# Running the linear attention and the expert layers inside the bias attention, through three shared PSUM banks

### What does this kernel compute?

```python
x = x + attn_a0(layernorm(x))   # 16 heads of 8, learned bias by distance, softmax   ("a_", bias attention)
x = x + ffn0(layernorm(x))      # top-1 of 8 experts, layernorm inside, gelu          ("f_", items of round 1)
x = x + attn_b0(layernorm(x))   # causal linear attention: relu features, cumulative  ("b_", linear attention)
x = x + ffn0(layernorm(x))      # the same experts again                              ("f_", items of round 2)
x = x + attn_a1(layernorm(x))   # relative attention, distances clipped at 128        ("r_")
x = x + ffn1(layernorm(x))      # shared and routed gated experts, top 2 of 8         ("g_")
x = x + attn_b1(layernorm(x))   # causal softmax attention, 16 heads of 64            ("c_")
x = x + ffn1(layernorm(x))                                                          # ("g_")

def attn_a0(x):                 # x [32, 256, 128] float32
    q, k, v = heads(x @ Wq + bq), heads(x @ Wk + bk), heads(x @ Wv + bv)
    attn = softmax(q @ k.T / sqrt(8) + rel_emb[:, i - j + 255], axis=-1)
    return merge(attn @ v)

def attn_b0(x):
    q, k, v = split(x @ qkv_w.T + qkv_b)
    q, k = relu(q) + 1e-6, relu(k) + 1e-6
    num = q . cumsum(k v^T);  den = max(q . cumsum(k), 1e-6)
    return (num / den) @ out_w.T + out_b

def ffn0(x):                    # picks one expert per token by argmax(x @ Wg.T)
    xhat = layernorm(x)
    y = sum over e of (top1 == e) * (gelu((xhat * s_e + b_e) @ W1_e + b1_e) @ W2_e + b2_e)
```

### Which lines change?

A class `Lane` hands out PSUM banks to short jobs in one fixed order: one semaphore counts the jobs that PE has filled, one per bank counts those that an engine has drained. A plan lists which jobs run at which of the 16 steps of which bias attention batch (slots 0 to 3), in 13 steps between (slot 4) and in the relative attention's batches (slots 5 to 8). In slots 0 to 3 the jobs share banks 5, 6 and 7. Linear attention batch 0 and expert item 1 are in slot 2, batch 1 with items 2 and 3 in slot 3, batch 2 with items 4 and 5 in slot 4, batch 3 with item 6 in slot 5, item 7 in slot 6. The expert items are taken singly, in a new order over the two rounds, and their choice of expert is made per item. The output of the bias attention now uses one bank instead of two, and its final transposes and divisions go by tile. The linear attention masks one bank at a time (128x512) where it masked two, and its weights come in the order it needs from the host, so their reordering on the chip is gone. The probability copies of a bias attention batch stay split by even and odd heads between DVE and ACT, and each follows its transpose by one step.

```diff
+class Lane:
+
+
+    def __init__(self, nc, banks, jobs):
+        self.nc, self.banks, self.jobs = nc, banks, jobs
+        self.filled = nc.alloc_semaphore("lane_filled")
+        self.drained = {k: nc.alloc_semaphore(f"lane_drained{k}") for k in sorted({k for _, k in jobs})}
+        self.place, self.on, self.turn = {}, {}, {}
+        turns = {k: 0 for k in self.drained}
+        for i, (key, k) in enumerate(jobs):
+            assert key not in self.place, key
+            turns[k] += 1
+            self.place[key], self.on[key], self.turn[key] = i + 1, k, turns[k]
+
+    def bank(self, *key):
+        return self.banks[:, self.on[key]]
+
+    def claim(self, *key):
+
+        if self.turn[key] > 1:
+            self.nc.tensor.wait_ge(self.drained[self.on[key]], self.turn[key] - 1)
+
+    def await_filled(self, engine, *key):
+        engine.wait_ge(self.filled, self.place[key])
+
+    def drain(self, instruction, *key):
+        instruction.then_inc(self.drained[self.on[key]], 1)
+
+    def await_drained(self, engine, *key):
+        engine.wait_ge(self.drained[self.on[key]], self.turn[key])
+
...
-    def dve_batch(n, side=nothing):
+    def dve_batch(n, side):
         for s in range(NH):
             if n == 0 and (s + 2) % GH == 0 and s + 2 < NH:
                 dve.wait_ge(bias_neg, (s + 2) // GH + 1)
@@ -450,55 +506,40 @@
                 maxima(n, s + 2)
             elif n < last:
                 maxima(n + 1, s + 2 - NH)
-            if s % 2:
+            if s and s - 1 in dve_copies(n):
                 dve_copy_pt(n, s - 1)
+            if s == 0 and later(n) and NH - 1 in dve_copies(n - 1):
+                dve_copy_pt(n - 1, NH - 1)
             if s == 2 and n + 2 < B:
                 norm(n + 2)
-            if s == 4 and later(n):
-                divide(n - 1)
-            if s == 5 and later(n):
-                add_result(n - 1)
-            if s in (6, 7) and later(n):
-                up["take_moments"](n - 1, s - 6)
-            if s == 12 and n < last:
-                copy_v(n + 1)
             side(s)
-        side(NH)
...
-    def pe_batch(n, side=nothing):
+    def pe_batch(n, side):
         for s in range(NH):
             if s + 3 < NH:
                 scores(n, s + 3)
             elif n < last:
                 scores(n + 1, s + 3 - NH)
-            transpose_p(n, s)
             if s == 1 and later(n):
                 values(n - 1, NG - 1)
-            if s == 3 and later(n):
-                transpose_out(n - 1)
-            if s == 5 and n + 2 < B:
-                transpose_x(n + 2)
-            if s == 7 and n + 2 < B:
-                project_qk(n + 2)
-            if s == 11 and n < last:
-                project_v(n + 1)
+            side(s)
+            transpose_p(n, s)
             if s in (5, 9, 13):
                 values(n, (s - 5) // 4)
-            side(s)
-        side(NH)
-
...
+    def scores(n, t, quad):
+
+        u, here, rows = n % 2, slice(t * P, (t + 1) * P), slice(quad * VW, (quad + 1) * VW)
+        if t == 0 and quad == 0:
+            pe.wait_ge(qk_sb, n + 1)
+        lane.claim("b_s", n, t, quad)
+        pe.matmul(lane.bank("b_s", n, t, quad), k_all[rows, u, here], qz[rows, u, :, here], start=True, stop=True,
+                  tile_position=(quad * VW, 0)).then_inc(lane.filled, 1)
+
+    def mask(n, t, quad):
+        half, b = divmod(quad, 2)
+        lane.await_filled(dve, "b_s", n, t, quad)
         if later(n):
-            dve.wait_ge(av_done, (n - 1) * NG + 2 * half + 2)
-        two = slice(2 * half, 2 * half + 2)
-        dve.tensor_tensor(am[:, half, t].rearrange("p b m q -> p (b m) q"), ps_s[:, two].rearrange("p b (m q) -> p (b m) q", q=P),
-                          every_block, ALU.mult).then_inc(m_done, 1)
-
-    def divide(n):
-        outs = ps_f.rearrange("p t (h v) -> p (t h) v", v=VW)
+            lane.await_filled(dve, "b_o", n - 1, half)
+        lane.drain(dve.tensor_tensor(am[:, half, t, b], lane.bank("b_s", n, t, quad).rearrange("p (m q) -> p m q", q=P), every_query, ALU.mult),
+                   "b_s", n, t, quad)
+
...
+def plan_jobs():
+
+
+
+
+
+    items = ((1, 0), (1, 1), (2, 0), (1, 2), (2, 1), (1, 3), (2, 2), (2, 3))
+    first, second = ([items.index((r, n)) for n in range(4)] for r in (1, 2))
+    b_scores = lambda n, k: [("b_s", n, k // 2, k % 2 * 2), ("b_s", n, k // 2, k % 2 * 2 + 1)]
+    steps = {
+        (0, 5): [("a_xt", 2)], (0, 7): [("a_qk", 2)], (0, 11): [("a_v", 1)], (0, 12): [("f_fold",)],
+
+        (1, 3): [("a_out", 0, 0), ("a_out", 0, 1)], (1, 5): [("a_xt", 3)], (1, 6): [("a_qk", 3)], (1, 7): [("f_xt", 0)],
+        (1, 8): [("f_logit", 0)], (1, 9): [("f_h", 0)], (1, 10): [("f_pick", 0)], (1, 11): [("f_mask", 0), ("a_v", 2)],
+        (1, 12): [("f_y", 0)], (1, 15): [("b_xt", 0)],
+
+        (2, 0): [("b_qk", 0)], (2, 1): [("b_v", 0)], (2, 2): [("b_state", 0)], (2, 3): [("a_out", 1, 0), ("a_out", 1, 1)],
+        (2, 4): b_scores(0, 0), (2, 5): b_scores(0, 1), (2, 6): b_scores(0, 2), (2, 7): b_scores(0, 3) + [("f_xt", 1)],
+        (2, 8): [("b_o", 0, 0), ("f_logit", 1)], (2, 9): [("b_o", 0, 1), ("f_h", 1)], (2, 10): [("b_out", 0, 0), ("f_pick", 1)],
+        (2, 11): [("b_out", 0, 1), ("f_mask", 1)], (2, 12): [("b_at", 0), ("f_y", 1)], (2, 13): [("b_y", 0), ("a_v", 3)],
+        (2, 15): [("b_xt", 1)],
+
+        (3, 0): [("b_qk", 1)], (3, 1): [("b_v", 1)], (3, 2): [("b_state", 1), ("f_xt", 2)], (3, 3): [("a_out", 2, 0), ("a_out", 2, 1)],
+        (3, 4): b_scores(1, 0) + [("f_logit", 2)], (3, 5): b_scores(1, 1), (3, 6): b_scores(1, 2) + [("f_pick", 2)],
+        (3, 7): b_scores(1, 3) + [("f_xt", 3)], (3, 8): [("b_o", 1, 0), ("f_logit", 3)], (3, 9): [("b_o", 1, 1), ("f_h", 2), ("f_h", 3)],
+        (3, 10): [("b_out", 1, 0), ("b_out", 1, 1), ("f_pick", 3)], (3, 11): [("b_at", 1), ("f_mask", 2)],
+        (3, 12): [("b_y", 1), ("f_mask", 3)], (3, 13): [("f_y", 2), ("f_y", 3)],
+
+        (4, 0): [("b_xt", 2)], (4, 1): [("b_qk", 2)], (4, 2): [("a_out", 3, 0), ("a_out", 3, 1), ("b_v", 2)],
+        (4, 3): [("b_state", 2), ("f_xt", 4), ("r_xt", 0)], (4, 4): b_scores(2, 0) + [("f_logit", 4)], (4, 5): b_scores(2, 1) + [("f_pick", 4)],
+        (4, 6): b_scores(2, 2) + [("r_qk", 0)], (4, 7): b_scores(2, 3) + [("r_v", 0), ("f_xt", 5)],
+        (4, 8): [("b_o", 2, 0), ("f_logit", 5), ("f_h", 4)], (4, 9): [("b_o", 2, 1), ("f_h", 5), ("f_mask", 4)],
+        (4, 10): [("b_out", 2, 0), ("b_out", 2, 1), ("f_pick", 5)], (4, 11): [("b_at", 2), ("f_y", 4), ("f_mask", 5)],
+        (4, 12): [("b_y", 2), ("f_y", 5), ("r_xt", 1)],
+
+        (5, 0): [("r_qk", 1), ("b_xt", 3)], (5, 1): [("f_xt", 6)], (5, 2): [("b_qk", 3), ("f_logit", 6)], (5, 3): [("b_v", 3)],
+        (5, 4): [("b_state", 3), ("f_h", 6)], (5, 5): [("f_pick", 6)], (5, 6): b_scores(3, 0), (5, 7): b_scores(3, 1),
+        (5, 8): b_scores(3, 2), (5, 9): b_scores(3, 3), (5, 10): [("b_o", 3, 0), ("f_mask", 6)], (5, 11): [("b_o", 3, 1), ("f_y", 6)],
+        (5, 12): [("b_out", 3, 0), ("b_out", 3, 1)], (5, 13): [("b_at", 3), ("r_v", 1)], (5, 14): [("b_y", 3)],
+
+        (6, 0): [("f_xt", 7)], (6, 1): [("r_xt", 2)], (6, 3): [("r_qk", 2), ("f_logit", 7)], (6, 5): [("f_h", 7)],
+        (6, 7): [("f_pick", 7)], (6, 8): [("f_mask", 7)], (6, 9): [("f_y", 7)], (6, 13): [("r_v", 2)],
+
+        (7, 1): [("r_xt", 3)], (7, 3): [("r_qk", 3)], (7, 13): [("r_v", 3)],
+    }
+    for n in range(4):
+        steps[5 + n, 16] = [("r_o", n, 0), ("r_o", n, 1)]
+        after = ((9, 0), (9, 1), (9, 2)) if n == 3 else ((6 + n, 2), (6 + n, 4), (6 + n, 6))
+        for at, jobs in zip(after, ([("r_out", n, 0), ("r_out", n, 1)], [("r_at", n)], [("r_y", n)])):
+            steps[at] = jobs + steps.get(at, [])
+    order = [(("a_xt", 0), 5), (("a_qk", 0), 6), (("a_v", 0), 7), (("a_xt", 1), 5), (("a_qk", 1), 6)]
+    turn = {}
+    for at in sorted(steps):
+        free = (5, 6, 7) if at < (4, 3) else (5, 6, 7, 0, 1, 2, 3, 4) if at < (5, 0) else (6, 7) if at < (8, 16) else None
+        for key in steps[at]:
+            if free:
+                turn[free] = turn.get(free, -1) + 1
+                order.append((key, free[turn[free] % len(free)]))
+            else:
+                order.append((key, 7 if key in (("r_o", 3, 1), ("r_out", 3, 1)) else 6))
+    return steps, order, [n for _, n in items], first, second
+
+
...
+        def dve_copies(n):
+            return range(0, NH, 2)
...
+        def jobs_of(engine_jobs, slot):
+
+
+            def side(s):
+                for key in steps.get((slot, s), ()):
+                    if key[0] in engine_jobs:
+                        engine_jobs[key[0]](*key[1:])
+            return side
+
+
...
+            side_of = functools.partial(jobs_of, a["dve_jobs"] | f["dve_jobs"] | b["dve_jobs"] | r["dve_jobs"])
+
+            a["dve_start"]()
             for n in range(B):
-                a["dve_batch"](n, in_a_first if n == 0 else whole_pair(f_pair, 0, in_a) if n == last else nothing)
+                a["dve_batch"](n, side_of(n))
```

(123 more changed lines are left out.)

1386 lines of the change are left out of this document (520 added, 866 removed).

### Where does the old version spend its time?

One profiled execution on the slowest core, in us unless ns is written; L12 is line 12 of the kernel. 1 busy time (PEld: TensorE's weight loads), 2 busy tenths in 40 slices (PEclk: granted clock), 3 DMA queues, 4 the chain that ended last, 5 costly groups with the idle time before them and its releaser, 6 DMA issues.

```text
span 607.4 us, 12153 instructions; the slowest of 8 cores (603.4 to 607.4 us)
## 1 busy us (share of the span) xinstructions
PE 506.1 (83%) x4072; PEld 373.7 (62%) x4072; DVE 375.6 (62%) x1285; ACT 311.3 (51%) x892; POOL 249.8 (41%) x476
## 2 busy tenths in 40 slices
PE   0278999769878859999999997899787999998884
PEld 0155667555555647878878785467454868785562
DVE  7579999648765463645545458357655466656566
ACT  1068999822122217465556554336455666766423
POOL 7464330157542362725083001613255363545334
PEclk9999999897898869999999999899987999998978
DMA  7554030011000040802030000000000000000000
GB/s 193 112 168 87 14 46 1 2 49 48 1 2 3 1 52 15 177 25 40 1 54 2 1 2 1 1 0 2 1 2 2 0 2 2 2 2 1 1 18 17
DMA packets 22380, 17.44 MB, mean 29 GB/s; under 512 B 3488, under 2 KB 20912, under 8 KB 21808
## 3 DMA queue, kind: packets, MB, share of 16 engines
q1 hardware_dynamic: 22320, 16.68, 13.0%
HBM read 9.86 MB, written 0.52 MB: 17 GB/s over the span
## 4 chain that ended last, share of the span: by engine, by line
PE 61%; DVE 17%; ACT 8%; issue 6%; POOL 5%; SPq 1%; DMA 1%; ACTq 0%; POOLq 0%; DVEq 0%
PE banks L1526 8%; PE banks L1544 4%; PE banks L2245 4%; PE banks L2275 3%; PE banks L1534 3%; PE banks L2228 3%; PE banks L1762 3%; PE banks L520 3%; PE banks L2287 2%; PE banks L1561 2%; PE banks L2254 2%; PE banks L685 2%; PE banks L2231 2%; PE banks L533 2%; PE banks L1045 2%
## 5 line engine op out<-in xcount | busy, mean ns | idle before, releaser
L2008 POOL TENSOR_SCALAR r_pt<-r_pt,c_share 128x128 f32<-128x128 f32 (+1 forms) x128 | 52.8, 425 | 87.3 <-DVE c_share L2130 87.0
L1312 ACT ACTIVATE r_prob<-banks,r_nmax 128x256 f32<-128x256 f32 x128 | 51.6, 485 | 54.1 <-DVE r_nmax L1417 54.1
L1417 DVE TENSOR_REDUCE r_nmax<-banks 128x2 f32<-128x512 f32 x64 | 41.2, 685 | 47.3 <-PE banks L1534 44.1
L317 ACT ACTIVATE a_prob<-a_sc,a_nmax 128x256 f32<-128x256 f32 x128 | 55.8, 504 | 19.2 <-DVE a_nmax L403 19.2
L1526 PE MATMUL banks<-r_kt,r_spread 128*128 128x256 f32 x256 | 61.4, 383 | 0.0
L113 POOL TENSOR_SCALAR root<-moments 128x2 f32<-128x2 f32 x32 | 6.1, 191 | 130.1 <-DVE moments L146 119.5
L2042 ACT ACTIVATE r_pt<-r_pt,c_nmax 128x128 f32<-128x128 f32 (+1 forms) x128 | 56.6, 449 | 0.0
L403 DVE CUSTOM_DVE_ANT_0 a_sc<-banks,a_bias 128x256 f32<-128x256 f32 x128 | 48.1, 418 | 7.7 <-PE banks L510 7.3
L2121 DVE CUSTOM_DVE_ANT_0 r_pt<-banks,c_mask 128x128 f32<-128x128 f32 (+1 forms) x128 | 37.9, 352 | 21.3 <-PE banks L2245 20.4
L1526 PEld LDWEIGHTS banks<-r_kt,r_spread 128*128 128x128 f32 x256 | 46.9, 193 | 5.5
L520 PE MATMUL banks<-ident,a_prob 128*128 128x128 f32 x256 | 39.8, 280 | 7.6 <-ACT a_prob L317 3.1
(11 more groups left out here) (271 smaller groups left out, 1198.3 us busy)
## 6 DMA issues: line engine op xcount, KB each, us to landing
a_bias<-in_a_bias SPq DMA_DIRECT2D x4, 1024.0 KB, 8.2
a_stack<-a_parts SPq DMA_DIRECT2D x48, 64.0 KB
r_stack<-r_parts SPq DMA_DIRECT2D x48, 64.0 KB
x_stream<-in_x SPq DMA_DIRECT2D x4, 128.0 KB, 2.6
g_w<-in_g_w SPq DMA_DIRECT2D x1, 512.0 KB, 4.4
c_wq<-in_c_wq SPq DMA_DIRECT2D x1, 512.0 KB, 7.0
c_wk<-in_c_wk SPq DMA_DIRECT2D x1, 512.0 KB, 7.8
c_wv<-in_c_wv SPq DMA_DIRECT2D x1, 512.0 KB, 8.0
```

Of the source, the lines that this page charges most:

```text
L317: ins = act.activation(prob[:, at, qt, :], sc[:, at, qt, :], ACT.Exp, bias=nmax[:, at, qt:qt + 1], scale=-1.0)
L1312: ins = act.activation(prob[:, s % 4, i, :], ps_s[:, s % 4, i * SEQ:(i + 1) * SEQ], ACT.Exp, bias=nmax[:, s % 4, i:i + 1], scale=-1.0)
L1417: dve.tensor_reduce(nmax[:, s % 4, :], ps_s[:, s % 4].rearrange("p (i k) -> p i k", i=2), AX.X, ALU.min).then_inc(m_done, 1)
L2008: ins = pool.tensor_scalar(prob[:, at, span], prob[:, at, span], 0.0, share[:, at, t:t + 1], ALU.add, ALU.mult)
```

### How long did it take before?

| what | value |
|---|---|
| time, median of 3 | 611.61 us (610.97 to 611.68) |
| profiled execution | 609.27 us |
| span of its slowest core | 607.4 us (cores 603.4 to 607.4) |
| granted TensorE clock of the cores | 0.934 to 0.948 |
| PE busy in the span | 506.1 us (83%) |
| DVE busy | 375.6 us (62%) |
| ACT busy | 311.3 us (51%) |
| POOL busy | 249.8 us (41%) |

### What was predicted before the run?

It took DVE to limit the bias attention, a chain of hand-overs the stretch between, and PE the relative attention; 18 - 60 + 18 = -24 us gave about 588, predicted as 589 us, range 573 to 605.

### What happened to the run time?

Change in run time: +6.5%.

The changed kernel is slower: the ratio of its time to that of the kernel before is 1.0645, 95% interval 1.0568 to 1.0721. With 611.6 us before, that is 651 us, 39 us more.

The account below looks back on a forecast made before the run.

Parts of the forecast that it names:

- the bias attention with jobs inside lasts 116 us: Bias attention: 26 us more DVE work, 107 us in all; at 0.92 busy it lasts 116 us, 18 more than before.
- the rest of the gain is work at a low clock: Whole kernel: PE waits removed by overlap are short (L674, 5.1 us); other gain is ACT and DVE idleness and low-clock work.
- what stays between takes 40 us instead of 100.5: Stretch between bias and relative attention: about 40 us for 26 us of DVE work, still a chain; minus 60 us.
- the relative attention gets 18 us: Relative attention, bound by PE: one linear batch (11 us) and about 7 us of expert matmuls; plus 18 us.
- The strongest way to the other side: Bias attention: some 50 small jobs each hold up scores and copies 1 us; about 614 us; chance of slower 0.12.

### Why was the prediction wrong?

It forecast 589 us (573 to 605), faster. The kernel takes 6.4% longer than before, some 651 us against 611.6.

**The main cause of the measured slowdown** is what the new places of the small jobs do to in-order queues. The largest loss: in the relative attention DVE's add of the result to the residual stream (both inputs in SBUF) now falls into GpSimd's 8.9 us pass over r_spread, and takes 6.9 and 8.5 us instead of 0.43; DVE's next probability copy, and PE behind it, wait for that. With the add moved six steps later in two batches, the kernel gained 15.7 us (ratio 1.0388 instead of 1.0645) and every such add took 0.42 to 0.44 us. Second: PE stands still for 8.4 us in the second bias batch, since GpSimd's queue had a wait for another batch ahead of the root for the first expert item; with the two exchanged the kernel gained 10.0 us. With both together it took 625.3 us. Third: ACT changes its table twelve times in these stages instead of four; with the changes gone on top the kernel took 612.7 us, 10 to 13 us less. The kernel before pays for four such loads too; if all weigh the same, the eight new ones are some 7 to 8 us, an estimate. The three together are then some 33 us of the 39.

By place, the slowdown is the relative attention, 175.3 us instead of 139.2, with nothing gained ahead of it: it starts at 228.7 us in both kernels. Of those 36.1 us the held adds are 15.5; the rest goes with the batch and the items moved there (PE got 16 to 18 us of work by them), and was not isolated. The forecast had counted on getting it back ahead of that stage, where the overlap's gain went into the second and third loss and into the new form of the jobs.

**That the bias attention with jobs inside lasts 116 us, with DVE at 0.92 busy as its limit: this step failed.** It lasted 147 us by the medians of the cores (31 to 178.3). The DVE work was forecast well (26 us more; 24 measured), the limit was not. PE's own sum was never made: it was busy for 85.0 of 98.3 us before; with 11 us for a linear batch and some 4 for an item, estimates of the kind that the forecast itself made for the relative attention, two of each give 115 us, more than DVE's 107. The measured PE work was larger still, 121 to 123 us in 31 to 180 us on the eight cores: the linear attention's score matmuls ran two side by side instead of four (1.19 us for a group of two where a group of four took 1.14), and part of them at a clock of 0.50 (2.08 us for such a group of two). In the third and fourth batch PE was busy for 39.1 of 44 and 40.6 of 45.5 us on the slowest core, DVE for 27.6 and 33.7. The second batch grew by 16 us, 8.4 of them one wait. How the rest of the growth divides was not isolated.

**That the rest of the gain is work at a low clock: this pointed the wrong way.** The low clock stayed with the linear attention and came into the third and fourth batch, which had run at 1.00 and 0.92; on the slowest core they now ran at 0.81 and 0.89, on the others at 0.96 to 1.00 and 0.85 to 0.92. With that attention's score matmuls taken over 128 rows instead of 32 the granted clock in 150 to 165 us was 1.00 on all cores instead of 0.55 to 0.90, and the kernel gained 6.8 us, though PE got some 11 us more of work by it.

**That what stays between takes 40 us instead of 100.5: nearly right.** It took 50.4 us by the medians of the cores (178.3 to 228.7) where it had taken 107.9 (120.8 to 228.7): 57.5 us less, and 60 were forecast. That the overlap as such is worth something was right too: with the third and fourth batch freed of the foreign jobs, in one execution, the relative attention started at 259.0 us instead of 228.7. But the reference for that gain was wrong. The jobs in their new form take 121 us one behind the other for three linear batches and five items; the old stage, with pairs of items and its own banks, did four linear batches and four items and more in 108 us. So 30 us of overlap bought no earlier start of the relative attention than before.

**That the relative attention gets 18 us: right for the work, and not enough.** PE was busy there for 136.1 us before and for 152 to 154 with the adds released, 16 to 18 more. The stage took 159.8 us then against 139.2, 20.6 us more; with the held adds 175.3. The forecast looked at which engine is full in that stage, and not at which two engines would meet.

**The strongest way to the other side, that the small jobs hold up scores and copies through the three shared banks, was given 0.12 and 614 us.** The direction came true and the mechanism only in part. Not many holds of about 1 us but a few long ones cost the time: one of 8.4 us in the bias attention came from GpSimd's queue, and the largest ones, 6.9 and 8.5 us, from two engines that met in the relative attention, which it did not name. Its price does not add up either: 50 us on 588 is 638, and a gain of 24 us gone twice over gives 636, not 614.

Against all that, the trade was poor even without the losses: in the kernel with both moves and no table changes the relative attention starts 13.7 us earlier than before (215.0 against 228.7) and lasts 17.4 us longer (156.6 against 139.2).

On the held add, the Trainium skill ("SBUF — State Buffer", section "SBUF: two separate sides") says that DVE and GpSimd share one pair of SBUF ports as an exclusive lock for the length of an instruction, and that a DVE instruction with two SBUF inputs needs it against a GpSimd instruction that reads SBUF. The trace agrees: the add with two SBUF inputs lasted until the 8.88 us pass was over, the one with an input in PSUM took 0.43 us during it. On the tables, the Trainium skill ("ScalarE: Activation LUTs", section "What ACT_TABLE_LOAD costs") puts a load at about 1283 ns plus a drain of about 1380 ns. The load agrees (1283 ns); the drain does not show here, as the load starts when the activation before it ends (84.71 + 0.84 us, then 85.57) and the next exponential when the load ends (85.57 + 1.28 us, then 86.86).

### What carries over to other kernels?

Before jobs are moved into a full stage, sum every engine's work in it, PE's too, at the clock that the moved work was seen to run at, and check whether matmuls that ran four side by side still do in their new places. Then look along each in-order queue for what stands next to the moved jobs: a long GpSimd pass beside a DVE operation with two SBUF inputs, a wait for a later batch ahead of a short urgent chain, a function of another table between exponentials. Compare the new form of the jobs, run by itself, with the old form, before counting overlap as gain.

### What did the runs show of the hardware that was not expected?

- A DVE add of 0.43 us became 6.94 and 8.5 us beside a GpSimd pass of 8.9 us, and dragged PE and its clock (0.70 in the ten us after) with it.
- TensorE's granted clock was 0.55 to 0.90 on the eight cores in 150 to 165 us, while PE was busy for 14.5 to 15.0 of the 15 us, with the linear attention's scores over 32 rows. With the scores over 128 rows it was 1.00 on all eight cores in the same stretch, and PE was as busy. How busy PE is does not tell its clock.
- At a granted clock of 1.00 four score matmuls over different quarters of the rows, issued together, took 1.14 us and two took 1.19 us; two over all 128 rows took 1.88 us.
- Twelve table loads of 1.28 us on an engine that idled for 40% of those batches (26 us busy of 44) were worth 10 to 13 us of the kernel's time.
